# An attention and expert kernel: the high part of the expert weights made by GpSimd, and the gate steps placed elsewhere

**Trace summary.** One profiled execution on the slowest core, in us unless ns is written; L12 is line 12 of the kernel. 1 busy time (PEld: TensorE's weight loads), 2 busy tenths in 40 slices (PEclk: granted clock), 3 DMA queues, 4 the chain that ended last, 5 costly groups with the idle time before them and its releaser, 6 DMA issues.

```text
span 1293.7 us, 24085 instructions
## 1 busy us (share of the span) xinstructions
PE 1105.7 (85%) x6434; PEld 710.0 (55%) x6435; DVE 771.4 (60%) x1507; ACT 664.4 (51%) x1233; POOL 573.3 (44%) x726
## 2 busy tenths in 40 slices
PE   3388898998989989899888615999999999999996
PEld 1133343343433434334333314888888889888895
DVE  2266676675876767767664252556555555655654
ACT  1068777685876767777667102333333333333332
POOL 5104252534434344444433434555555555555552
PEclk9669998896998979989676557999999999999999
DMA  7649494773955839559565650253635262222220
GB/s 188 87 70 178 146 182 148 101 181 130 143 195 94 199 102 155 195 88 202 205 202 196 207 217 19 40 131 75 167 73 134 37 162 44 33 39 41 33 40 6
DMA packets 69278, 157.98 MB, mean 122 GB/s; under 512 B 12308, under 2 KB 30620, under 8 KB 66868
## 3 DMA queue, kind: packets, MB, share of 16 engines
q1 hardware_dynamic: 34020, 73.90, 29.5%
q0 software_dynamic: 33888, 77.94, 22.2%
q10 hardware_dynamic: 1296, 5.24, 1.1%
HBM read 79.98 MB, written 52.61 MB: 102 GB/s over the span
## 4 chain that ended last, share of the span: by engine, by line
PE 62%; ACT 13%; DVE 10%; issue 7%; DVEq 4%; DMA 3%; POOL 1%; SPq 0%; POOLq 0%; ACTq 0%
PE psMax L662 16%; PE psT L639 13%; PE psO L495 7%; PE psT L484 7%; ACT probs L706 5%; PE psMax L650 4%; PE psM L516 3%; ACT Qs L746 3%; DVE negmax L853 3%; PE psM L546 3%; PE psMax L470 2%; PE psM L530 2%; DMA Qs<-zrows 2%; ACT wsplit L755 2%; DVEq L1129 1%
## 5 line engine op out<-in xcount | busy, mean ns | idle before, releaser
L853 DVE TENSOR_REDUCE negmax<-psMax 128x2 f32<-128x1024 f32 x256 | 310.7, 1222 | 128.8 <-PE psMax L470 127.3
L706 ACT ACTIVATE probs<-psT 128x512 f32<-128x512 f32 x512 | 291.5, 599 | 86.0 <-PE psT L484 80.4
L484 PE MATMUL psT<-Qs,Ks 51*128 51x512 f32 x512 | 233.4, 520 | 43.6 <-ACT probs L706 31.9
L470 PE MATMUL psMax<-Ks,Qs 51*128 51x512 f32 x512 | 227.7, 523 | 22.0 <-DMA Qs<-zrows 18.2
L639 PE MATMUL psT<-Ws,XT 128*128 x852 | 229.9, 405 | 2.5 <-DVE XT L1133 1.3
L662 PE MATMUL psMax<-Ws,hT 128*128 x1704 | 218.1, 284 | 6.8 <-DVE hT L1145 6.8
L662 PEld LDWEIGHTS psMax<-Ws,hT 128*128 128x128 f32 x1704 | 205.3, 188 | 10.0 <-issue 10.0
L484 PEld LDWEIGHTS psT<-Qs,Ks 51*128 51x128 f32 x512 | 92.6, 207 | 187.3 <-ACT probs L706 139.6
L820 ACT CAST hT<-psMax 128x512 fp32r<-128x512 f32 x142 | 76.4, 590 | 226.2 <-PE psMax L650 226.2
L639 PEld LDWEIGHTS psT<-Ws,XT 128*128 128x128 f32 x852 | 151.4, 190 | 29.4 <-issue 3.1
L495 PE MATMUL psO<-probs,V 128*32 128x512 f32 x1024 | 159.3, 699 | 1.2 <-ACT probs L706 1.2
(11 more groups left out here) (162 smaller groups left out, 1306.0 us busy)
## 6 DMA issues: line engine op xcount, KB each, us to landing
wparts<-wsplit POOLq DMA_DIRECT2D x32, 1024.0 KB, 5.5
raw<-W POOLq DMA_DIRECT2D x32, 512.0 KB, 6.5
Ws<-wparts SPq DMA_DIRECT2D x16, 1024.0 KB
Ws<-wparts SPq DMA_DIRECT2D x32, 512.0 KB
Qs<-Qhi SPq DMA_DIRECT2D x32, 256.0 KB
Ks<-Khi SPq DMA_DIRECT2D x32, 256.0 KB
xA<-x SPq DMA_DIRECT2D x9, 512.0 KB, 5.9
cT<-ctxT SPq DMA_DIRECT2D x8, 512.0 KB
```

Source lines behind the costliest of these rows:

```text
L470: last = nc.tensor.matmul(psMax[:, 2 * (qt % 2) + par, :], Qs[rows, q, pair, qt * P:(qt + 1) * P].bitcast(F32R), Ks[rows, q, pair, :].bitc ...
L484: nc.tensor.matmul(psT[:, hh % 2, :], Ks[rows, q, 2 * g + hh // 2, kt * P:(kt + 1) * P].bitcast(F32R), Qs[rows, q, 2 * g + hh // 2, :].bit ...
L706: nc.scalar.activation(probs[:, j % 2, hh, :], psT[:, hh % 2, :], ACT.Exp, scale=SCALE).then_inc(exp_rd, 1)
L853: v.tensor_reduce(both[:, :, QT * (pair % 2) + qt], psMax[:, 2 * (qt % 2):2 * (qt % 2) + 2, :], AX, ALU.max, negate=True).then_inc(max_rd, 1)
```

**Old kernel.**

| | before |
|---|---|
| time, median of 3 runs | 1292.47 us (1291.57 to 1295.35) |
| time of the profiled execution | 1295.25 us |
| span of the profile | 1293.7 us |
| TensorE matmul busy | 1105.7 us, 85% |
| VectorE busy | 771.4 us, 60% |
| ScalarE busy | 664.4 us, 51% |
| GpSimd busy | 573.3 us, 44% |
| mean granted TensorE clock | 0.897 |
| share of the chain of waits: TensorE, ScalarE, VectorE | 62%, 13%, 10% |
| the high parts on ScalarE (L755): in the chain | 2% |

**Computes.**

```python
x = x + xattn(layernorm(x), ctx, mask, Wq, Wk, Wv, Wo)    # 8 batches x 512 rows x 256, 16 heads of 16
x = x + moe(layernorm(x), Wg, W1, b1, W2, b2)             # 8 experts, top 2, 256 -> 1024 -> 256

def xattn(q_in, mem, mask, Wq, Wk, Wv, Wo):
    q, k, v = heads(q_in @ Wq.T), heads(mem @ Wk.T), heads(mem @ Wv.T)
    scores = where(mask, q @ k.T / sqrt(16), -inf)
    return merge(softmax(scores) @ v) @ Wo.T

def moe(xt, Wg, W1, b1, W2, b2):                          # in groups: here all 4096 tokens
    logits = xt @ Wg
    gates = softmax(logits)
    idx1 = argmax(gates); idx2 = argmax(logits without idx1)
    w1, w2 = gate1 / (gate1 + gate2 + 1e-9), gate2 / (gate1 + gate2 + 1e-9)
    pos1 = running count of idx1; pos2 = running count of idx2 + sum(mask1)
    keep = pos < 2048                                     # capacity
    h = gelu(xe @ W1 + b1); ye = h @ W2 + b2              # exact gelu, W1 and W2 of the expert
    return ye[idx1, pos1] * (w1 * keep1) + ye[idx2, pos2] * (w2 * keep2)
```

**Patch.** The copies of the raw weights into the high part leave ScalarE with their eight places in the steps; GpSimd now makes four copies of 128x256 for each chunk right before its four subtractions, with no semaphore between the engines. The last four gate parts move from (12, 3), (13, 1), (13, 3) and (14, 3) to (14, 1), (14, 3), (15, 1) and (15, 3), a pair being a step and its quarter. The job Pp (running counts of the chosen experts) moves from the middle of step 15 to its end.

```diff
--- before.py
+++ after.py
@@ -67,18 +67,16 @@
 
 JOBS = [(["T0n"], ["T1n"]), (["N3p"], ["Q0n"]), (["R1"], ["K0n"]), (["M1p"], ["K1n"]), ([], ["Q1n"]), (["N0"], ["O0p"]),
         (["R2"], ["O1p"]), ([], ["V0n"]), ([], ["U0p"]), (["U1p"], ["Lp"]), (["R3"], ["N1"]), (["M0"], ["V1n"]), ([], []),
-        ([], ["N2"]), (["R0n"], []), (["Pp"], [])]
+        ([], ["N2"]), (["R0n"], []), ([], ["Pp"])]
 AHEAD = ["T0n", "T1n", "Q0n", "K0n", "K1n", "Q1n", "V0n", "V1n", "R0n"]
 
 
 NORM_SLOTS = [(2, 1), (2, 3), (3, 1), (3, 3)]
 H2_SLOTS = [(7, 2), (7, 3), (8, 0), (8, 1)]
-GATE_SLOTS = [(10, 1), (11, 1), (11, 3), (12, 1), (12, 3), (13, 1), (13, 3), (14, 3)]
+GATE_SLOTS = [(10, 1), (11, 1), (11, 3), (12, 1), (14, 1), (14, 3), (15, 1), (15, 3)]
 
 PUT_STEPS = [14, 2, 6, 10]
 PUT_SLOTS = [(0, 2), (0, 3), (1, 1), (1, 2)]
-
-SPLITS = [(4, 0), (4, 2), (7, 0), (7, 2), (11, 0), (11, 2), (13, 0), (13, 2)]
 FIRST, MID, LAST, TAIL = range(4)
 
 
@@ -274,7 +272,6 @@
         scat = sem("scat")
         tiles_done = sem("tiles_done")
         w_raw = [sem(f"w_raw{i}") for i in range(2)]
-        w_hi = sem("w_hi")
         w_lo = sem("w_lo")
         w_st = [sem(f"w_st{i}") for i in range(2)]
         w_in = sem("w_in")
@@ -746,14 +743,6 @@
                 nc.scalar.copy(Qs[r:r + 2, q, 2 * g + pl, :].bitcast(F32R),
                                mx[m:m + 2, g % 2, :]).then_inc(mput, 1)
 
-            def split(e, c, half):
-
-                if half == 0:
-                    wait(act, w_st[c % 2], 16 * (2 * e + c // 2))
-                    act.wait_ge(w_raw[c % 2], 16 * (2 * e + c // 2 + 1))
-                cols = slice(half * CHUNK // 2, (half + 1) * CHUNK // 2)
-                nc.scalar.copy(wsplit[:, c % 2, 0, cols].bitcast(F32R), raw[:, c % 2, cols]).then_inc(w_hi, 1)
-
             act.wait_ge(wload, 16 * 6)
             for dst, src in ((wq_sb, Qlo), (wk_sb, Klo)):
                 for k in range(KD):
@@ -784,8 +773,6 @@
                                 g = PUT_STEPS.index(j - s)
                                 ready = number(b, kind, "R0n" if g == 0 else f"R{g}") + 1
                                 put_max(b + (1 if g == 0 else 0), g, PUT_SLOTS.index((s, hh)), 1 - q if g == 0 else q, ready)
-                        if (j, hh) in SPLITS:
-                            split(b, *divmod(SPLITS.index((j, hh)), 2))
                         if (j, hh) == (10, 3) and kind != FIRST:
                             gate(b)
                     for name in after:
@@ -1218,9 +1205,15 @@
 
             def split(e, c, kind):
 
-                pool.wait_ge(w_hi, 2 * (4 * e + c + 1))
-                for i in range(4):
-                    cols = slice(i * CHUNK // 4, (i + 1) * CHUNK // 4)
+                wait(pool, w_st[c % 2], 16 * (2 * e + c // 2))
+                pool.sem_inc(pool_step, 1)
+                pool.wait_ge(w_raw[c % 2], 16 * (2 * e + c // 2 + 1))
+                pool.sem_inc(pool_step, 1)
+                parts = [slice(i * CHUNK // 4, (i + 1) * CHUNK // 4) for i in range(4)]
+                for cols in parts:
+                    g.tensor_copy(wsplit[:, c % 2, 0, cols].bitcast(F32R), raw[:, c % 2, cols])
+                pool.drain()
+                for cols in parts:
                     last = g.tensor_tensor(wsplit[:, c % 2, 1, cols].bitcast(F32R), raw[:, c % 2, cols],
                                            wsplit[:, c % 2, 0, cols], ALU.subtract)
                 last.then_inc(w_lo, 1)
```

**After the run.** New time over old: 0.9756, so faster.

The changed kernel takes 1260.8 us (median of 4 runs, 1257.19 to 1272.99) against 1292.02 us for the kernel before on the same chip: a ratio of 0.9756, 95% interval 0.9719 to 0.9793, or 31 us less. Its runs differ among themselves more than those of before, and in step with the clock: the one of 1257.19 us had a mean granted clock of 0.915, the one of 1272.99 us 0.897.

A forecast was written before the change was run, and what follows sets the result against it. It took TensorE's waits to bound the attention stage, about 80 us a batch. From 1292.5 us it took 30 us for the gate parts and 8 us for ScalarE's relief: 1254, rounded up to 1256 us, range 1238 to 1282 us.

The forecast's parts named there:

- TensorE waits 2.4 to 2.9 us in step 14 for VectorE's gate parts: Step 14, transpose of the next batch's first row maxima: waits 2.73 us for VectorE; later batches should wait 0.24 us.
- This is worth 30 us, nearly all of it clock: Attention stage: without the long waits, some 5 us less for each of six batches, 30 us, nearly all clock.
- The relief of ScalarE: ScalarE loses 64 copies, 39.5 us; TensorE takes over most of the gain, so 1 us a batch, 8 us.
- GpSimd gains about 10 us of copies a batch: GpSimd takes over the copies, perhaps 10 us a batch, and has more idle time than that.
- The rival named for a slower time: GpSimd's copies slow VectorE and delay the second norm, about 1 us a batch; clock drops stay; 1300 us; slower 0.06.
- the clock drops: Granted clock at 0.50 for some 15 us after the long wait; the way to a slower time had these stay.
- The later Pp: Prefix counts come about half a step later, and GpSimd's slack takes that.
- overrated first term: Attention stage: 30 us from gate parts 4 to 6 leaving steps 12 and 13, nearly all of it clock.
- a second that holds only beside the first: ScalarE's lost copies into the high part, counted as 1 us a batch, 8 us.
- the first cause: Gate parts on VectorE among the last maxima hold up TensorE's transpose in step 14, by 2.73 us.

**Why the prediction was right in the sum and wrong in its parts.**

The forecast was 1256 us within 1238 to 1282 us, faster with a chance of 0.88; the kernel took 1260.8 us. The main cause of the gain is the placing of the gate parts, which no longer hold up TensorE's transpose in step 14: with them and Pp moved alone the kernel took 1270.5 us, ratio 0.9828, 22 of the 31 us. The other 9 to 10 us came with the high parts' move from ScalarE to GpSimd, which gained only once the gate parts were out of the way.

- *TensorE waits 2.4 to 2.9 us in step 14 for VectorE's gate parts, and moving them ends that.* Right. The waits over six batches fell from 16.1 us to 2.0 us with the gate parts moved alone, and with operations of the same kind put back at their places the wait was 2.8 to 3.9 us and the time 1286.5 us. VectorE was as busy after as before (348.7 and 348.8 us over the six batches); its place on TensorE's path changed.
- *This is worth 30 us, nearly all of it clock, because the clock falls after the long wait and will stay up without it.* This step failed, in cause and in size. With the gate parts and Pp moved alone and the wait down to 0.3 us, the clock still fell to 0.50 (1.2 GHz) behind the same transpose in each of batches 1 to 5, for 10 to 14 us where it had been 14 to 20 us. These moves were worth 22 us, over six batches 14.0 us of idle time and only 6.3 us of clock. The long wait and the slow stretch stood next to each other in the trace, and I took one for the cause of the other; batch 0, which had no long wait and still showed a fall, was the warning. The Trainium skill, "TensorE: Matmul & The Clock Gate", section "Loop structure matters more than you think", says that VectorE's copy of a result out of PSUM doesn't break TensorE's warmth (its higher clock), with the next matmuls following immediately. Here the transpose came 0.3 us behind VectorE's reader of PSUM and the clock fell all the same, so the trace doesn't bear this out for these places. The same page of the Trainium skill, in "A second HAM failure mode: psum-queue depth-cycling", tells of a kernel in which very short idle times between groups of matmuls make the clock swing. That fits a fall ahead of which TensorE was busy for 5.67 of 7.70 us, with waits of 0.3 to 0.7 us, but none of the runs proves it.
- *The relief of ScalarE is worth 1 us a batch, 8 us.* Right for the change as a whole (1270.5 to 1260.8 us), but as a term of its own it was wrong: with the high parts moved alone the kernel took 1295.5 us, ratio 1.0015. TensorE idled 6.6 us less over six batches, and its matmuls took 11.8 us more, since the clock was low for longer behind the transpose in step 14 (some 99 us in all, before 82) and fell a second time in five of six batches around the gate logits (31 us, before 3). With wider matmuls added there that second fall was gone in four of the six batches. That the term came out near its 8 us in the whole change is luck: from 1270.5 us with the gate parts and Pp moved, ScalarE's relief led to 1247.2 us where GpSimd's copies were left out, and the copies took over half of that back.
- *GpSimd gains about 10 us of copies a batch and its idle time takes them.* The work was over-sized (16 copies of 394 ns are 6.3 us a batch), and the conclusion failed. The idle time ahead of its inverse roots went in 5 of 17 cases, one of them made TensorE wait 2.1 us, and without the copies the changed kernel took 1247.2 us: they cost 14 to 16 us, in six batches 1.5 us by idle time and 9.1 us by slower matmuls. The rival named for a slower time was there in part: GpSimd's copies stretched VectorE's operations by 6.1 us over six batches, and the transpose in step 14 waited 4.4 us in all where it waited 1.2 us without them. The second norm was delayed to TensorE's cost in one batch only, and the clock drops became shorter instead of staying.
- *The later Pp, the running counts, costs nothing.* Not tried alone; with the gate parts it went into a gain of 22 us.

So an overrated first term, a second that holds only beside the first, and an overlooked cost add up to a sum close to the measurement: 1270.5 us with the gate parts and Pp, 10 us less with the high parts moved, after 14 to 16 us given back to GpSimd's copies. The forecast had the first cause right; its closeness to 1260.8 us owes something to luck.

**What to carry to other kernels.**

Look for small work of an engine that stands between the last input of a transpose or reduction and its use, and move it to where that engine idles: here that was worth more than taking 39.5 us off a busy engine. A slow-clock stretch that follows a wait is not shown to come from it: look for a batch or stage that has the one without the other before the clock is put into the sum. And price both halves of a change apart and together, since here 22 us and nothing made 31 us. Work moved to an engine with idle time isn't free either: ask whose operations it stretches.

**What the runs showed of the hardware.**

- The mean granted clock of one and the same kernel varied from run to run, and its time with it: for the changed kernel 1257.19 us at 0.915 and 1272.99 us at 0.897, with small VectorE operations put back at the old places of the gate parts 1273.39 us at 0.906 and 1292.12 us at 0.889. So a change of 10 us in such a kernel needs several runs.
- The clock also fell while TensorE ran without a gap. With wider matmuls added behind the gate logits, in batch 4, TensorE was busy for 3.98 of 4.00 us (434 to 438 us) at a clock of 1.00, and then for 4.00 of 4.00 us at 0.57.
- 50 us of copies on GpSimd, nearly all of them beside TensorE and hardly waited for directly, went with 9 to 20 us more of matmul time over six batches. That they lengthen TensorE's waits for VectorE is shown (from 1.2 to 4.4 us over the six batches); the step from there to the clock is not.
- Small VectorE operations stretched beside GpSimd's copies: the 16 instructions of one operation of 128x32 with both inputs in SBUF took 192 ns at the median and up to 953 ns in the changed kernel, and with GpSimd's copies left out 192 ns at the median and 194 ns at most. VectorE's busy time over six batches was 348.7 us with the copies and 342.6 us without. The Trainium skill, "SBUF — State Buffer", section "SBUF: two separate sides", states that a VectorE operation with two SBUF inputs and a GpSimd operation that reads SBUF exclude each other at a shared pair of ports; the trace agrees in these 16. The operations of the same shape put back at the old places of the gate parts took 193 ns at the median, 1195 ns at the longest and 351 ns in the mean over the six batches, which fits it too, but no run takes GpSimd's copies from beside those.
